# A new order of every engine's operations in a pipelined audio tower, with the experts' fold split in two

### What does this kernel compute?

```python
h = frames @ dct.T                                  # 16 x 938 x 128
# attention block, on layernorm(h); a residual goes on each block
q = exp(rmsnorm(xq @ Wq.T)); k = exp(rmsnorm(xk @ Wk.T)); v = xv @ Wv.T
A_t = lam * A_{t-1} + k_t v_t^T;  z_t = lam * z_{t-1} + k_t   # 4 heads of 32
att = g * (q_t A_t / q_t.z_t) @ Wo.T
x = x + att;  x = x + gelu(layernorm(x) @ W1.T) @ W2.T
# expert block, on layernorm(h): sequence b has expert b % 8
x_attn = normed @ attn_w.T + attn_b + xf
y = gelu(x_attn @ fc1_w[e].T + fc1_b[e]) @ fc2_w[e].T + fc2_b[e]
out = gelu(y @ next_w.T + next_b)
```

### What was edited?

- `body` of every engine (SyncE, GpSimd, ScalarE, VectorE, TensorE) has a new order. The split into rounds turns with it: queries and keys are projected at the end of `at(0)`, chunks 6 and 7 of the recurrence and the first half of `w1s` go to `at(2)`, and the last transposes `oTs(b, 1)` to `at(3)`.
- On TensorE a chunk's `pairs_a` and `pairs_b` and one `scan` mostly stand together, and other products stand between two chunks.
- `USES`, the sharing of the five banks, follows the new order.
- The fold is in two parts: experts 0 to 4 behind the DCT products as before, experts 5 to 7, the bias and the transpose of the table behind the first transposes `nTs(0, 1)`. `fc2` is loaded in two halves with a semaphore each.
- No operation is added or dropped, and no product changes its shape.

The diff, cut: of the five `body` lists only TensorE's new one is shown.

```diff
@@ -27,11 +27,11 @@
 
 LAST = 3
 USES = [
-    [("w2_0", 2), ("w1_11", 2), ("qT0", 1), ("nmT0", 2), ("at0", 2), ("f1_01", 2), ("zt", 1), ("f1_10", 2), ("rT1", 1), ("f1_12", 2), ("oT1", 2), ("wo1", 1), ("w1_03", 1)],
-    [("n2T1", 2), ("w1_10", 2), ("w1_13", 2), ("w2_1", 2), ("v1", 1), ("n1T1", 2), ("f2_0", 2), ("nT1", 0), ("q0", 0)],
-    [("dct0", 0), ("w1_12", 2), ("v0", 1), ("qT1", 1), ("f1_00", 2), ("u", 1), ("at1", 2), ("rT0", 1), ("f1_13", 2), ("f2_1", 2), ("n2T0", 1), ("q1", 0)],
-    [("k1", 1), ("g0", 1), ("g1", 1), ("f1_02", 2), ("f1_11", 2), ("oT0", 2), ("w1_00", 1), ("w1_02", 1)],
-    [("k0", 1), ("kT0", 1), ("n1T0", 2), ("kT1", 1), ("dct1", 0), ("nmT1", 2), ("f1_03", 2), ("nT0", 0), ("wo0", 1), ("w1_01", 1)],
+    [("qT0", 1), ("w1_01", 2), ("kT1", 1), ("w1_13", 2), ("nmT0", 2), ("f1_02", 2), ("nT1", 0), ("f1_10", 2), ("f1_13", 2), ("f2_1", 2)],
+    [("w1_00", 2), ("dct1", 0), ("w1_03", 2), ("g0", 1), ("w1_10", 2), ("zt", 1), ("f1_01", 2), ("n1T1", 2), ("oT0", 2), ("q0", 0), ("n2T0", 1)],
+    [("kT0", 1), ("v0", 1), ("w1_02", 2), ("g1", 1), ("rT0", 1), ("f1_03", 2), ("nT0", 0), ("at1", 2), ("f1_12", 2), ("k0", 0)],
+    [("v1", 1), ("qT1", 1), ("n2T1", 2), ("w1_11", 2), ("w2_1", 2), ("at0", 2), ("rT1", 1), ("nmT1", 2), ("wo0", 1), ("k1", 0)],
+    [("oT1", 3), ("dct0", 0), ("wo1", 2), ("w2_0", 2), ("w1_12", 2), ("u", 1), ("n1T0", 2), ("f1_00", 2), ("f2_0", 2), ("f1_11", 2), ("q1", 0)],
     ...
@@ -284,9 +286,12 @@
             sp.dma_start(dct[:, :], A["dct"]).then_inc(s_dct, 16)
 
             def weights():
-                sp.dma_start(hid[:, :, :].rearrange("p j (a n) -> p (j a) n", a=2), A["fc2"].rearrange("e d n -> d e n")).then_inc(s_fc2, 16)
-                for dst, src in ((wnext, A["wnextT"]), (fc2b, A["fc2bT"])):
-                    sp.dma_start(dst[:, :], src).then_inc(s_fc2, 16)
+                sp.dma_start(wnext[:, :], A["wnextT"]).then_inc(s_fc2, 16)
+                for i, done in ((0, s_fc2), (1, s_fc3)):
+
+                    sp.dma_start(hid[:, 2 * i:2 * i + 2, :].rearrange("p j (a n) -> p (j a) n", a=2),
+                                 A["fc2"][E // 2 * i:E // 2 * i + E // 2, :, :].rearrange("e d n -> d e n")).then_inc(done, 16)
+                sp.dma_start(fc2b[:, :], A["fc2bT"]).then_inc(s_fc3, 16)
     ...
@@ -445,15 +450,18 @@
             act.wait_ge(s_lam, 1)
             nc.scalar.activation(lam[:, 1:2], lam[:, 0:1], ACT.Exp, scale=-1.0).then_inc(s_lam, 1)
 
-            def fold():
-                for i in range(E):
+            def fold(experts):
+                for i in experts:
                     act.wait_ge(s_gp, i + 1)
-                    nc.scalar.activation((x2, nl2, t_sum, v)[i // 2][:, four(i % 2), :], by_tile(spare[i % 4][:, :]), ACT.Copy).then_inc(s_gc, 1)
+                    nc.scalar.activation((x2, nl2, t_sum, v)[i // 2][:, four(i % 2), :], by_tile(spare[i % len(spare)][:, :]), ACT.Copy).then_inc(s_gc, 1)
+
+            def fold_rest():
+                fold(range(EARLY, E))
                 act.wait_ge(s_gp, E + 1)
-                nc.scalar.activation(f2b[:, :], spare[E % 4][:, 0:E], ACT.Identity, bias=col("nx_b")).then_inc(s_gc, 1)
+                nc.scalar.activation(f2b[:, :], spare[E % len(spare)][:, 0:E], ACT.Identity, bias=col("nx_b")).then_inc(s_gc, 1)
 
                 act.wait_ge(s_rpT, 1)
     ...
@@ -473,6 +481,8 @@
                 before(act, mix[3], b, 1, 1)
                 nc.scalar.activation(hl[:, 1 + HALF * g:1 + HALF * g + width[g]], bk(f"nT{g}")[:, 0:width[g]], ACT.Identity,
                                      scale=col("ln1_g"), bias=col("ln1_b")).then_inc(hl_ok, 1)
+                if first(b) and g == 1:
+                    fold_rest()
     ...
@@ -864,81 +864,118 @@
     ...
-            def fold():
-
-                pe.wait_ge(s_fc2, 3 * 16)
+            def fold(experts):
+
                 fc2 = hid[:, :, :].rearrange("p j (a n) -> p (j a) n", a=2)
-                for i in range(E):
-                    if i >= 4:
-                        pe.wait_ge(s_gc, i - 3)
+                for i in experts:
+                    if i == E // 2:
+                        pe.wait_ge(s_fc3, 2 * 16)
+                    if i >= len(spare):
+                        pe.wait_ge(s_gc, i - len(spare) + 1)
                     for j in range(4):
-                        last = mm(spare[i % 4][:, P * j:P * j + P], fc2[:, i, P * j:P * j + P], wnext[:, :], start=True, stop=True)
+                        last = mm(spare[i % len(spare)][:, P * j:P * j + P], fc2[:, i, P * j:P * j + P], wnext[:, :], start=True, stop=True)
                     last.then_inc(s_gp, 1)
-                pe.wait_ge(s_gc, E - 3)
-                mm(spare[E % 4][:, 0:E], wnext[:, :], fc2b[:, :], start=True, stop=True).then_inc(s_gp, 1)
+
+            def fold_first():
+                pe.wait_ge(s_fc2, 2 * 16)
+                fold(range(EARLY))
                 pe.wait_ge(s_w, 13 * 16)
+
+            def fold_rest():
+                fold(range(EARLY, E))
+
+                pe.wait_ge(s_gc, E - len(spare) + 1)
+                mm(spare[E % len(spare)][:, 0:E], wnext[:, :], fc2b[:, :], start=True, stop=True).then_inc(s_gp, 1)
                 pe.wait_ge(s_tab, 1)
-                pe.wait_ge(s_gc, E - 2)
-                nc.tensor.transpose(spare[(E + 1) % 4][:, 0:P], rp[:, 1:P + 1], ident[:, :]).then_inc(s_rpT, 1)
+                pe.wait_ge(s_gc, E - len(spare) + 2)
+                nc.tensor.transpose(spare[(E + 1) % len(spare)][:, 0:P], rp[:, 1:P + 1], ident[:, :]).then_inc(s_rpT, 1)
                 pe.wait_ge(s_gc, E + 1)
                 pe.wait_ge(s_end, 1)
                 pe.wait_ge(s_init, 2)
@@ -960,12 +997,14 @@
                 pe.wait_ge(x_in, nth(b, 32, 32))
                 product(dst, xT, dct, g).then_inc(dct_ok, 1)
                 if first(b) and g == 1:
-                    fold()
+                    fold_first()
 
             def nTs(b, g):
                 dst = free_bank(pe, b, f"nT{g}")
                 pe.wait_ge(nl_ok, nth(b, 2, g + 1))
                 transposed(dst, lambda m: nl[:, m, :], tiles(g)).then_inc(nT_ok, 1)
+                if first(b) and g == 1:
+                    fold_rest()
     ...
@@ -1131,74 +1170,98 @@
             def body(at):
-...
+                if (b := at(2)) is not None:
+                    pairs_a(b, 6); pairs_b(b, 6); scan(b, 5)
+                if (b := at(1)) is not None:
+                    qkTs(b, 0, 0)
+                if (b := at(2)) is not None:
+                    w1s(b, 0, 0)
+                if (b := at(1)) is not None:
+                    qkTs(b, 1, 0)
+                if (b := at(3)) is not None:
+                    oTs(b, 1)
+                if (b := at(2)) is not None:
+                    pairs_a(b, 7); scan(b, 6); pairs_b(b, 7)
+                if (b := at(0)) is not None:
+                    dcts(b, 0)
+                if (b := at(1)) is not None:
+                    qkv(b, "v", 0)
+                if (b := at(2)) is not None:
+                    w1s(b, 0, 1)
+                if (b := at(0)) is not None:
+                    dcts(b, 1)
+                if (b := at(2)) is not None:
+                    scan(b, 7)
+                if (b := at(1)) is not None:
+                    qkv(b, "v", 1); qkTs(b, 1, 1)
+                if (b := at(2)) is not None:
+                    w1s(b, 0, 2); attends(b, 1); w1s(b, 0, 3)
+                if (b := at(1)) is not None:
+                    qkTs(b, 0, 1); pairs_a(b, 0); pairs_b(b, 0)
+                if (b := at(2)) is not None:
+                    w2s(b, 0)
+                if (b := at(1)) is not None:
+                    gates(b, 0)
+                if (b := at(2)) is not None:
+                    n2Ts(b, 1)
+                if (b := at(1)) is not None:
+                    pairs_a(b, 1); pairs_b(b, 1)
+                if (b := at(2)) is not None:
+                    w1s(b, 1, 0); w1s(b, 1, 1); w1s(b, 1, 2); w1s(b, 1, 3)
+                if (b := at(1)) is not None:
+                    pairs_a(b, 2); scan(b, 0); us(b)
+                if (b := at(2)) is not None:
+                    w2s(b, 1); nmTs(b, 0)
+                if (b := at(1)) is not None:
+                    gates(b, 1)
+                if (b := at(2)) is not None:
+                    n1Ts(b, 0); ats(b, 0)
+                if (b := at(1)) is not None:
+                    zts(b); pairs_a(b, 3); scan(b, 1); pairs_b(b, 2)
+                if (b := at(2)) is not None:
+                    f1s(b, 0, 0)
+                if (b := at(1)) is not None:
+                    rTs(b, 0)
+                if (b := at(2)) is not None:
+                    f1s(b, 0, 1)
+                if (b := at(1)) is not None:
+                    rTs(b, 1)
+                if (b := at(2)) is not None:
+                    f1s(b, 0, 2); f1s(b, 0, 3)
+                if (b := at(1)) is not None:
+                    pairs_b(b, 3); scan(b, 2)
+                if (b := at(2)) is not None:
```

(103 more changed lines are left out.)

149 lines of the change are left out of this document (46 added, 103 removed).

### What does the profiler show before the change?

One profiled execution on the slowest core, in us unless ns is written; L12 is line 12 of the kernel. 1 busy time (PEld: TensorE's weight loads), 2 busy tenths in 40 slices (PEclk: granted clock), 3 DMA queues, 4 the chain that ended last, 5 costly groups with the idle time before them and its releaser, 6 DMA issues.

```text
span 1150.0 us, 44714 instructions
## 1 busy us (share of the span) xinstructions
PE 1065.1 (93%) x18851; PEld 809.4 (70%) x18851; DVE 934.5 (81%) x2848; ACT 614.0 (53%) x1100; POOL 301.0 (26%) x174
## 2 busy tenths in 40 slices
PE   5579999899999999899999999999999999999997
PEld 5567677676766777677777867777676776867664
DVE  3888869798877989869898888979688887987752
ACT  3336627465554656536564663746456363654733
POOL 3123132131321233133122313222132320313120
PEclk8889999999989999999999999999999999999999
DMA  5331222313023231312323231242313223220310
GB/s 181 130 102 35 84 71 67 112 62 106 28 67 118 67 102 60 109 37 67 119 67 94 60 111 42 68 119 67 94 46 102 66 67 112 63 87 29 109 41 18
DMA packets 51494, 91.55 MB, mean 80 GB/s; under 512 B 9536, under 2 KB 26592, under 8 KB 51296
## 3 DMA queue, kind: packets, MB, share of 16 engines
q1 hardware_dynamic: 51296, 88.69, 25.1%
HBM read 19.50 MB, written 9.78 MB: 25 GB/s over the span
## 4 chain that ended last, share of the span: by engine, by line
PE 89%; issue 5%; DVE 3%; DMA 1%; ACT 1%; SPq 1%; POOL 0%; DVEq 0%; ACTq 0%
PE bank L950 12%; PE bank L955 10%; PE bank L1097 10%; PE bank L1119 9%; PE bank L1090 9%; PE bank L1125 9%; PE bank L1052 7%; PE bank L1027 3%; PE bank L1030 3%; PE bank L1113 3%; PE bank L1035 3%; PE bank L990 3%; PE bank L1070 2%; PE bank L1074 2%; PE bank L979 2%
## 5 line engine op out<-in xcount | busy, mean ns | idle before, releaser
L525 ACT ACTIVATE px<-bank 128x512 f32<-128x512 f32 (+1 forms) x128 | 72.5, 567 | 202.7 <-PE bank L1035 202.7
L783 DVE COPY_PREDICATED px<-mask,bank 128x512 f32<-128x512 uint32 (+1 forms) x128 | 88.8, 694 | 84.3 <-issue 77.0
L421 POOL TENSOR_TENSOR t_sum<-x,hs 128x512 f32<-128x512 f32 x32 | 40.6, 1269 | 441.8 <-DMA out<-t_sum 236.0
L1052 PEld LDWEIGHTS bank<-qx,ki 128*32 128x32 f32 x7680 | 95.1, 111 | 52.3 <-issue 45.1
L1052 PE MATMUL bank<-qx,ki 128*32 128x16 f32 x7680 | 105.4, 193 | 23.9 <-issue 17.4
L1119 PE MATMUL bank<-xa,f1w 128*128 128x512 f32 (+1 forms) x256 | 122.2, 581 | 1.3 <-issue 1.3
L1097 PE MATMUL bank<-w,hid 128*128 128x128 f32 x1024 | 119.7, 275 | 1.5 <-ACT hid L544 1.5
L1097 PEld LDWEIGHTS bank<-w,hid 128*128 128x128 f32 x1024 | 116.9, 192 | 2.9 <-ACT hid L544 2.9
L1090 PE MATMUL bank<-c,w 128*128 128x512 f32 (+1 forms) x256 | 111.4, 568 | 1.8 <-ACT c L538 1.8
L544 ACT ACTIVATE hid<-bank 128x512 f32<-128x512 f32 (+1 forms) x128 | 72.0, 563 | 73.9 <-PE bank L1090 71.7
L425 POOL TENSOR_TENSOR rr<-vv,nhalf 128x8 f32<-128x8 f32 x32 | 65.5, 2047 | 174.1 <-DVE vv L675 174.1
(11 more groups left out here) (140 smaller groups left out, 2400.0 us busy)
## 6 DMA issues: line engine op xcount, KB each, us to landing
qx<-qq SPq DMA_DIRECT2D x256, 96.0 KB, 2.2
hs<-hs SPq DMA_DIRECT2D x32, 532.0 KB, 3.3
v<-v_f SPq DMA_DIRECT2D x16, 512.0 KB
gz<-gate_f SPq DMA_DIRECT2D x16, 512.0 KB
xT<-in_xT SPq DMA_DIRECT2D x16, 468.5 KB
f1w<-in_fc1T SPq DMA_DIRECT2D x16, 256.0 KB, 2.8
f2w<-g_dram SPq DMA_DIRECT2D x16, 256.0 KB, 3.3
out<-t_sum SPq DMA_DIRECT2D x16, 256.0 KB, 2.3
```

What stands on the lines that cost most here:

```text
L783: V.copy_predicated(px[c % 2][0:n, :, 0:n], mask[0:n, 0:n].rearrange("p (o m) -> p o m", o=1).to_broadcast([n, HEADS, n]), bank[DIAG][0:n, ...
L1052: last = mm(D[WIN * w:WIN * w + WIN, :, WIN * w + j:WIN * w + WIN:EIGHT], ki[:, j, k0 + WIN * w:k0 + WIN * w + WIN], x[:, :, t0 + j:t0 + W ...
```

### What were the times without the change?

| | |
|---|---|
| time, median of 3 runs | 1145.07 us (1144.04 to 1149.05) |
| the profiled execution | 1151.89 us, its span 1150.0 us |
| TensorE busy | 1065.1 us (93%), 18851 products |
| TensorE weight loads busy (overlap products) | 809.4 us (70%), 18851 |
| VectorE / ScalarE / GpSimd busy | 934.5 us (81%) / 614.0 us (53%) / 301.0 us (26%) |
| granted TensorE clock, mean | 0.976 of full speed |
| chain that ended last | TensorE 89%, issue 5%, VectorE 3%, DMA 1% |
| DMA queue of instructions | 151 packets, 2.47 MB |
| TensorE's waits put down to "issue", all lines | 44.7 us |

### What did the forecast say?

The prediction took TensorE to set the time and summed 1145 - 29 (idle time) + 3 (new waits) - 4 (start) + 3 (end) = 1118 us, with 1099 to 1139 us as the range.

### Faster or slower?

Change in run time: -4.2%.

| | before | after |
|---|---|---|
| time, median of 4 runs | 1144.55 us | 1094.87 us (1093.95 to 1096.16) |
| ratio | | 0.9577 (95% interval 0.9537 to 0.9618) |
| the profiled execution, its span | 1151.89, 1150.0 us | 1096.16, 1094.2 us |
| mean granted TensorE clock | 0.976 | 0.991 |

What follows compares the result with a forecast made beforehand.

Steps and rivals of the forecast that it cites:

- The start: First 20 us, TensorE busy for only 9.94: the split fold with its earlier semaphore should save about 4 us.
- the clock: TensorE's granted clock, read as 0.99 in the 200 us from 450; the sum has no term for it.
- What bounds the kernel, and what the stalls are: TensorE sets the time; its stalls in the recurrence's small products are instruction blocks of 256 not fetched yet.
- How much of the idle time goes: Steady part, 120 to 1040 us: of TensorE's 39 us idle, three quarters (29 us) go; 3 us of new waits come.
- The end: Last 20 us, TensorE busy for 16.21: the last sequence has more work left alone, costing about 3 us.
- The strongest rival: Steady part: VectorE, 85% busy, makes TensorE wait about 3 us in each of 16 rounds, 1164 us; slower by over 0.5%: 0.09.

### Why the kernel became faster, and where the prediction was right and wrong

The main cause: TensorE no longer runs out of instructions. It gets them in blocks of 256, and a block of small products, used up in under about 3.6 us, mostly ended before the next one had come. From 120 to 1040 us, 41 gaps of over 0.45 us from one instruction's start to the next, 48.7 us in all, stood at block boundaries before the change, and one of 1.2 us after it; 36 of the 41 stood behind such a short block. TensorE was idle for 39.2 us at the 41 boundaries, out of 40.3 us of idle time in the whole stretch. With 128 extra instructions ahead of the old order, which shift it by half a block, the gaps stayed at the boundaries (30, 39.3 us) and so stood at other operations. In the steady rounds a microsecond of gap cost 0.80 us by a fit of the length of 26 rounds of the old order to their gaps and their time at half clock, which makes 35.7 us in 13 rounds.

Two terms of the forecast of 1118 us failed, both on the low side. The start was put at 4 us and gave 15.4 us, and the clock was put at nothing and gave 11.0 us.

- **What bounds the kernel, and what the stalls are.** The prediction said that TensorE sets the time and that the stalls are blocks that have not come yet, because two neighbouring stalls had 252 products and as many weight loads between them. This was right: with 8 semaphore instructions they lay 512 apart, exactly two blocks.
- **How much of the idle time goes.** The prediction took 39 us of idle time in the steady part, of which three quarters, 29 us, would go, less 3 us of new waits. Nearly all of it went, 40.3 to 1.0 us, and no new wait appeared. The three quarters had no row behind them. The new order has no block from 120 to 1040 us that lasts under 3.62 us. Its one gap stands behind a block of 6.6 us whose successor's packet started 5.3 us late.
- **The term left out, the clock.** The sum held the clock for constant (0.99 in the stretch that it read). After the longest stalls the granted clock fell: eight `wo` products took 2.08 us instead of 1.05 us behind a stall of 2.44 us. From 120 to 1040 us the kernel before spent 27.3 us at half clock and the kernel after none. A microsecond at half clock cost 0.46 us by the fit, so 11 us in the 13 steady rounds with 23.9 us of it.
- **The start.** The prediction gave the split fold 4 us. With the fold in one piece again and all else kept, the kernel took 1104.03 us instead of 1094.87, so the split is worth 8 to 9 us. The step gave the split about what the earlier semaphore alone saves, as the fold begins 3.7 us sooner. But the split also puts the first sequence's transposes ahead of the last three experts. They start 8.1 us sooner (16.35 us against 24.45 us with the fold in one piece), and all that waits for them starts sooner too. In all, TensorE reached its 3410th instruction, from which the steady rounds are counted, 15.4 us earlier. Of the other 7 us or so, about 4 are an estimate for gaps at block boundaries by the same 0.80: up to there the kernel before has five, 5.1 us, and the kernel after none. The rest is not told apart.
- **The end.** 3 us more were forecast; behind the last steady round the new order is 1.0 us longer.
- **The strongest rival,** that VectorE would meet the new order badly at 3 us a round, did not come about: twelve of 13 rounds took 64.67 to 64.85 us. It was no idle worry. When products were moved in TensorE's order alone, such waits came each time. With small products of three chunks moved towards one another there was a wait of 0.8 us a round for a bank (1126.66 us in all). With the large products taken out from between two chunks at two places it was 4.3 us a round (1250.26 us). With spacing put into the old order at two places there was a wait of about 1 us a round for a late transfer; that kernel had half the gaps (23.2 us) and still took 1162.63 us, more than before.
- **What was given back.** More, smaller groups of small products mean more switches between products whose weights have 32 columns and those with 128. With five more switches there and back, and nearly nothing else changed, every round became 1.27 us longer (1114.62 us in all), about 0.2 us each. The new order has 20 changes a round against 12; net, its stall-free round is 0.2 to 0.3 us longer than the old one's by the fit.

By the terms, in microseconds of the profiled spans, whose difference of 55.8 us is 6 us above that of the medians (the profiled execution of before lay 7 us above its median): gaps 35.7 - 1.0 = 34.7, clock 11.0, longer rounds -3.4 (13 x 0.26), which makes 42 against 41.4 measured; the start 15.4; the end -1.0. The prediction had 26 for the steady part, 4 and -3. The gaps and the clock are priced by the fit. No kernel was run that takes the old order's gaps away and leaves all else as it was.

### What carries over to other kernels?

When stalls are put down to "issue", number the engine's instructions and take the remainder by the block size that the instruction queue's packets give: if the stalls share one remainder, the code does not come fast enough, as it was here. The cure is no alignment but spacing: no 256 instructions in a row that last under about 3.6 us, wherever the boundary falls; it held when everything was shifted by half a block, up to one gap of 1.2 to 1.8 us behind a packet that started late. Spacing has a price (0.2 us for each group of small products) and moves waits to banks, transfers and other engines, so the orders of all engines have to be drawn up together; the spacing put into TensorE's order alone halved the stalls and made the kernel slower.

### What did the runs show of the hardware?

- In none of the nine kernels were two blocks of 256 instructions fetched less than 3.3 us apart, and TensorE never began a block less than 2.17 us after its packet had started. In the kernel before, a block used up in about 2 us was mostly followed by a gap of 0.9 to 2.2 us. Of ten short blocks whose successor's packet had started before TensorE entered them, seven were followed by none.
- A packet can start late, 1.8 to 8.3 us after TensorE has entered a block, and then even a block of 9.9 us ends in a gap (0.76 us). The DMA engines were busy ahead of most such packets of the kernel before (share 0.93 to 1.03), but not ahead of the one of the kernel after (0.03). What holds the packets up was not run by itself.
- Behind each gap of over 2 us of the kernel before the granted clock fell to half for a while, and its cost comes on top: a round of 64.5 us without either, by the fit, became 70.5 us with 3.74 us of gaps and 6.8 us at half clock.
- A switch between products with 32 columns of weights and products with 128 costs TensorE about 0.1 us each way (an estimate, half of the 0.2 us there and back) and shows as busy time.
- 64 products of 8 columns with 128 rows and 128 columns of weights, in float32, took 10.55 us at the start, 165 ns each, and made the fold begin 9.3 us later and the kernel 10 us longer: small products are not free where TensorE has next to nothing to wait for (0.97 us here).
